# Cross-attention stage: the first batch's output projection spread over two steps, its layernorm one step later, the gated feed-forward's first product moved behind another product

**Profile.** How to read it: one execution, slowest core, us unless ns; L and a number is a source line. 1 busy time by engine, 2 the same in 40 slices (tenths; PEclk the granted TensorE clock), 3 DMA queues, 4 the chain that set the end, 5 groups by cost and what they waited for, 6 DMA issues and landing times.

```text
span 430.0 us, 7108 instructions
## 1 busy us (share of the span) xinstructions
PE 415.5 (97%) x2652; PEld 278.0 (65%) x2652; DVE 271.6 (63%) x502; ACT 246.8 (57%) x547; POOL 228.6 (53%) x245
## 2 busy tenths in 40 slices
PE   8999999999999999999999999999989999999997
PEld 5644664576655766555665685645759667766697
DVE  2777736686884768557767646813976765576454
ACT  3865555565557466466654424647763777577343
POOL 5689101037785699356654556669324756566010
PEclk9999999999999999999999999999999999999999
DMA  7700000000000100000000101000100100000001
GB/s 248 247 0 3 1 2 0 2 0 2 0 2 1 29 11 0 2 0 2 0 0 2 50 1 38 1 2 19 56 0 4 47 2 2 0 2 1 2 2 49
DMA packets 8146, 8.89 MB, mean 21 GB/s; under 512 B 561, under 2 KB 6385, under 8 KB 8113
## 3 DMA queue, kind: packets, MB, share of 16 engines
q1 hardware_dynamic: 8112, 8.45, 6.2%
HBM read 7.92 MB, written 0.52 MB: 20 GB/s over the span
## 4 chain that ended last, share of the span: by engine, by line
PE 84%; DVE 9%; ACT 4%; issue 2%; POOL 1%; POOLq 0%
PE PV L812 13%; PE ST L781 11%; PE ST L401 7%; PE M L758 4%; PE ST L783 4%; PE ST L932 3%; PE ST L858 3%; PE ST L734 2%; ACT PT L1581 2%; PE ST L904 2%; PE DEN L826 2%; PE ST L736 2%; PE M L845 2%; PE ST L960 2%; DVE maxw L1991 2%
## 5 line engine op out<-in xcount | busy, mean ns | idle before, releaser
L1949 DVE TENSOR_REDUCE maxw<-M 128x1 f32<-128x512 f32 x128 | 83.8, 687 | 35.1 <-PE M L758 34.8
L1363 POOL TENSOR_TENSOR psums<-psums,PT 128x1024 f32<-128x1024 f32 x32 | 76.4, 2389 | 2.5
L1359 POOL TENSOR_TENSOR psums<-PT 128x1024 f32<-128x1024 f32 x16 | 38.2, 2389 | 74.2 <-ACT PT L1534 74.1
L781 PE MATMUL ST<-R 64*128 64x512 f32 x384 | 71.8, 400 | 0.5 <-DVE R L1985 0.5
L812 PE MATMUL PV<-PT,V 128*64 128x512 f32 x256 | 58.7, 599 | 0.0
L781 PEld LDWEIGHTS ST<-R 64*128 64x128 f32 x384 | 46.6, 184 | 17.1 <-issue 11.5
L1382 POOL TENSOR_TENSOR PT<-PT,maxw 128x512 f32<-128x512 f32 x32 | 34.5, 1079 | 42.6 <-DVE maxw L1998 42.6
L758 PE MATMUL M<-R 64*128 64x512 f32 x128 | 55.8, 447 | 0.0
L1581 ACT ACTIVATE PT<-ST,maxw 128x154 f32<-128x154 f32 x92 | 34.5, 394 | 15.5 <-DVE maxw L1991 15.3
L1534 ACT ACTIVATE PT<-ST 128x512 f32<-128x512 f32 x64 | 34.5, 595 | 9.6 <-PE ST L783 9.5
L812 PEld LDWEIGHTS PV<-PT,V 128*64 128x64 f32 x256 | 16.9, 136 | 35.3 <-issue 35.2
(11 more groups left out here) (311 smaller groups left out, 892.4 us busy)
## 6 DMA issues: line engine op xcount, KB each, us to landing
Wo<-in_wo SPq DMA_DIRECT2D x2, 512.0 KB, 6.5
xnT<-in_xT SPq DMA_DIRECT2D x2, 256.0 KB, 3.6
psums<-in_sel SPq DMA_DIRECT2D x1, 512.0 KB, 5.0
X<-in_x SPq DMA_DIRECT2D x1, 512.0 KB, 7.0
w<-in_w SPq DMA_DIRECT2D x2, 256.0 KB, 7.3
PT<-in_wq SPq DMA_DIRECT2D x1, 512.0 KB, 8.3
PT<-in_wk SPq DMA_DIRECT2D x1, 512.0 KB, 8.7
PT<-in_wv SPq DMA_DIRECT2D x1, 512.0 KB, 8.6
```

Of the source, the lines that this page charges most:

```text
L781: return pe.matmul(u[:, h, :], R[head(h), g % 3, part_k, 1, k], R[head(h), g % 3, part_q, 0, :], start=(n == 0), stop=False)
L1359: ins = pool.tensor_tensor(u, p[:, 0], p[:, 1], ALU.add)
L1363: ins = pool.tensor_tensor(u, u, p[:, c], ALU.add)
L1949: dve.tensor_reduce(maxw[:, g % 2, 0, at:at + 1], take()[:, :], AX, ALU.max, negate=True).then_inc(m_free, 1)
```

**Old kernel.**

- median of three runs: 431.62 us
- the profiled execution: its time, its span: 431.77 us, 430.0 us
- TensorE busy over the span: 415.5 us (97%)
- VectorE, ScalarE, GpSimd busy: 63%, 57%, 53%
- TensorE busy in 358 to 370 us: 12.00 of 12.00 us
- TensorE busy in 370 to 382 us: 11.60 of 12.00 us
- TensorE busy in 382 to 394 us: 10.97 of 12.00 us; ScalarE 9.65, VectorE 8.63
- TensorE busy in 394 to 406 us: 11.65 of 12.00 us
- TensorE busy in 406 to 418 us: 12.00 of 12.00 us
- granted TensorE clock: 1.00 throughout

**Computes.**

```python
def _attn(xq, xc, Wq, Wk, Wv, Wo, bo):          # 16 heads of 64
    q, k, v = heads(xq @ Wq), heads(xc @ Wk), heads(xc @ Wv)
    attn = softmax(einsum('bnhd,bshd->bhns', q, k) * 64 ** -0.5)
    out = einsum('bhns,bshd->bnhd', attn, v).reshape(B, N, 1024)
    return out @ Wo + bo

def _geglu_ff(x, Wp, bp, Wf, bf):
    a, gate = split(x @ Wp + bp, 2)             # 512 features each
    return a * gelu(gate) @ Wf + bf

x = _L0_xattn_ref(x, ctx_768, ...)              # a cross-attention block with a feed-forward
x = _attn(_ln(x, g1, b1), _ln(x, g1, b1), Wq1, Wk1, Wv1, Wo1, bo1) + x
x = _attn(_ln(x, g2, b2), context, Wq2, Wk2, Wv2, Wo2, bo2) + x
x = _geglu_ff(_ln(x, g3, b3), Wp, bp, Wf, bf) + x
```

**Patch.** On TensorE, quad 5 gets pieces 0 and 1 of batch 0's output projection and quad 6 gets pieces 2 and 3, where quad 5 had all four. The turning over of batch 0's last layernorm (`turn3(3, 0)`) goes from the end of quad 6 to the end of quad 7, and with it the layernorm's work on GpSimd and ScalarE. Behind quad 7, quad 6's values come first, then `gated(0)`, and `gated(1)` stands behind all of quad 7's turns instead of between them. ScalarE and VectorE are reordered to match.

```diff
 TensorE, inside the loop over quads c
-                    if c == 5:
-                        piece_out(2, 0, 0)
+                    if c == 6:
+                        piece_out(2, 0, 2)
                     scores_q(c, 2)
                     if c > 1:
                         turn_q(c - 1, 2)
...
                     if c == 5:
-                        piece_out(2, 0, 1)
+                        piece_out(2, 0, 0)
+                    if c == 6:
+                        piece_out(2, 0, 3)
                     scores_q(c, 3)
                     turn_q(c - 1, 3, 4)
...
-                    if c == 6:
+                    if c == 7:
                         turn3(3, 0)
...
                     if c == 5:
-                        piece_out(2, 0, 2)
-                        piece_out(2, 0, 3)
+                        piece_out(2, 0, 1)
 TensorE, behind the loop
-            gated(0)
             weigh_q(QUADS - 2)
             turn_q(QUADS - 1, 0, 1)
+            gated(0)
+            turn_q(QUADS - 1, 2, 3, 4)
             gated(1)
-            turn_q(QUADS - 1, 2, 3, 4)
-            gated(2)
             weigh_q(QUADS - 1)
             loaded("wf")
+            gated(2)
             gated(3)
             out_last(0)
 GpSimd
-                if c == 6:
+                if c == 7:
                     normal(3, 0, X)
 ScalarE, inside the loop
-                    if c == 6:
+                    if c == 7:
                         root(3, 0)
-                    if c == 7:
-                        scale_features(3, 0)
 ScalarE, behind the loop
+            scale_features(3, 0)
             act.preload_act_table_set("gelu_and_others")
+            weighted_q(QUADS - 2)
             gate(0)
-            weighted_q(QUADS - 2)
             gate(1)
+            weighted_q(QUADS - 1)
             gate(2)
-            weighted_q(QUADS - 1)
             gate(3)
 VectorE, inside the loop: residual_piece follows the pieces
-                    if c == 7:
-                        trailing_features(3, 0)
...
 VectorE, behind the loop
             inverse_q(QUADS - 1, 3)
-            glu(0)
+            trailing_features(3, 0)
             read_turn(QUADS - 1, 0, 1, 2, 3, 4)
-            for n in range(1, 4):
+            for n in range(4):
                 glu(n)
```

More of the change, by code:

```diff
@@ L2120, in cross_attention @@
                         residual_piece(1, 1, 0)
-                    if c == 5:
-                        residual_piece(2, 0, 0)
+                    if c == 6:
+                        residual_piece(2, 0, 2)
                     maxima_q(c, 2)
@@ L2130, in cross_attention @@
                     if c == 5:
-                        residual_piece(2, 0, 1)
+                        residual_piece(2, 0, 0)
+                    if c == 6:
+                        residual_piece(2, 0, 3)
                     if c == 3:
@@ L2142, in cross_attention @@
                     if c == 5:
-                        residual_piece(2, 0, 2)
                         inverse_q(c, 3)
-                        residual_piece(2, 0, 3)
+                        residual_piece(2, 0, 1)
                     if c == 6:
```

**After the run.** Change in run time: +0.58%.

The kernel takes 433.87 us after the change (median of 4 runs, 433.45 to 434.24), against 431.4 us before (430.81 to 431.93). The ratio is 1.0058, with a 95% interval of 1.0042 to 1.0074: slower by about 2.5 us.

A forecast was written before the change was run, and what follows sets the result against it. The prediction took TensorE to bound this stretch, with 1.78 us of idle time at most to regain. It summed 1.03 us returned and about 0.3 us given back to 0.7 us net: 430.9 us, range 429.9 to 432.2 us.

The forecast's parts named there:

- no measurable change: Whole kernel: a time within 0.3% of the kernel before, chance 0.62; faster had 0.24, slower 0.14.
- The step that failed: Behind quad 7: layernorm passes and low part, about 2 us, run beside quad 6's 2.9 us values, so gated(0) finds them ready.
- The strongest way to the other side: Quads 5 and 7 lose fill, ScalarE's last exponentials come late, gated(0) waits over 2 us: 433.1 us; slower overall had 0.14.
- The small terms: TensorE's short waits from quad 6 on: 1.03 us returned, about 0.3 us given back.
- The wait of 0.40 us before the last turn made during quad 6: TensorE, quad 6's end: the moved pieces give VectorE time to copy, so this 0.40 us goes.
- The 0.40 us before the last turn made during quad 7: TensorE, end of quad 7: no new filler ahead of it, so this 0.40 us stays.
- At quad 5's values 0.32 us: Forecast says quad 7's values: 0.32 us wait for ScalarE's layernorm passes goes, less perhaps 0.2 us for the values' ring place.
- at quad 6's values 0.1 to 0.2 us: Behind quad 7: turn3's 0.5 us covers the last turned tile's copy instead of gated(0), short by 0.1 to 0.2 us.
- the 0.35 us at quad 7's own turns: TensorE, quad 7's turns: no new filler ahead of them, so this 0.35 us wait stays.
- net gain of 0.7 us: Whole kernel: 1.03 us of TensorE's waits returned, about 0.3 us given back, 0.7 us net.
- The bracketed waits: TensorE's five short idle times from quad 6 on, 1.78 us in all, taken as the most that reordering could return.

**Why the prediction was wrong.**

The prediction gave 430.9 us, with a range of 429.9 to 432.2 us, and called no measurable change the likeliest. The kernel took 433.87 us.

**The main cause.** The subtraction that writes the layernorm's low part on VectorE took 4.71 us instead of 0.66 us, since the change moved it into a run of GpSimd instructions, and TensorE stood idle for 2.85 us before `gated(0)`, GEGLU's first product. With GpSimd held still during the subtraction and nothing else altered, it took 0.69 us, the idle time vanished, and the kernel took 429.97 us: 1.35 us faster than the kernel before, which took 431.32 us beside it. The two profiled executions, with and without the delay, differ by 4.24 us (434.24 and 430.00 us): TensorE began `gated(0)` 3.06 us later (397.28 against 394.22 us), and from there to the last output projection it took 1.20 us more (11.76 against 10.56 us), at the lower clock for part of it. With GpSimd's run left as it is and one input of VectorE's instruction read from PSUM instead (which left the layernorm's shift out of the low part), it took 0.75 us and the kernel 429.96 us. With GpSimd's run 1.69 us shorter, the bias moved behind the subtraction, it took 3.07 us and the kernel 432.05 us.

**The step that failed** is "The layernorm's passes and its low part (about 2 us in all) run beside quad 6's values, 2.9 us on TensorE, so gated(0) should find them ready." The two ScalarE passes took 1.35 us as expected. The low part took 4.71 us. The 2 us fit its duration at the old place, 0.66 us, where GpSimd was idle when it began; what GpSimd does at the new place does not enter the prediction. GpSimd scales quad 7's tiles there and adds the last bias, 389.53 to 396.48 us without a gap. The change closed a gap in that run: GpSimd now does the layernorm's normalisation in front of quad 7's scalings (386.44 to 389.56 us), and the second and third of them follow each other at once, where GpSimd stood idle for 0.90 us between them before. The trace of the kernel before held the sign. Of its five such subtractions of 128x512 on line 1926, three ran beside GpSimd and took 1.17, 2.06 and 2.83 us, the other two 0.66 and 0.69 us; and TensorE waited 0.64 us for the one of 1.17 us.

**The strongest way to the other side** was the right wait for a wrong reason. It named `gated(0)` waiting over 2 us for the layernorm, at 433.1 us, because ScalarE would come late with the last exponentials. ScalarE was in time: its passes ended at 392.29 us, and with GpSimd held still they ended at about the same point and `gated(0)` had no wait. That 433.1 us lies near the 433.87 us measured is luck.

**The small terms.** The prediction added up short waits of TensorE that the new order takes away or brings. The wait of 0.40 us before the last turn made during quad 6 went, as predicted. The 0.40 us before the last turn made during quad 7 was predicted to stay; it went too. VectorE no longer makes the low part ahead of the copy that this turn waited for, which fits, though no run tried it alone. In its place the layernorm's turn waited 0.40 us for GpSimd's normalisation, a wait that the prediction did not have. At quad 5's values 0.32 us were to shrink to 0.2 us, and 0.31 us were left; at quad 6's values 0.1 to 0.2 us were to come, and 0.18 us came. With the subtraction free, the 0.35 us at quad 7's own turns stayed, as predicted.

**The size of the gain.** The prediction expected a net gain of 0.7 us. Without the delay the reordering gives 1.35 us by the medians, with an interval of 0.6 to 1.7 us that holds the 0.7 us. The profiled stretch is the closer measure: from quad 5's first turn to the last output projection it took 47.74 us before and 46.56 us with GpSimd held still, 1.18 us less, so the net of 0.7 us was too small. The bracketed waits account for 0.54 us of that (1.78 against 1.24 us). Part of the rest is that a wait costs more than its bracket: at the wait of 0.40 us before, two groups of four transposes began 1.00 us apart, where they begin 0.44 us apart without one, so 0.56 us were lost. The remainder was not traced to single rows.

**The clock.** Behind the idle time TensorE's granted clock fell to 0.50 for about 3.4 us in the profiled run. The two timed runs with a mean clock of 0.996 took 0.7 to 0.8 us more than the two with 1.000. When the wait was 1.21 us long, with the bias moved behind the subtraction, the profile showed 1.00 in the five windows of one microsecond from 396 to 401 us. As the mean clock was 1.000 in two of the four timed runs of the changed kernel too, this does not show that the shorter wait is what kept it up. The Trainium skill, in "TensorE: Matmul & The Clock Gate", part 1 (the HAM clock gate), says that the engine has two clocks, 1.2 and 2.4 GHz, and is put at the lower one after being idle. On the two levels the trace agrees: 0.50 for about 3.4 us, behind 2.85 us of idle time.

**What to carry to other kernels.**

When an instruction of VectorE moves, look at what GpSimd does at its new place, above all if both inputs of it lie in SBUF: here it had to let eight of GpSimd's instructions pass. Look too at how far the durations of one line spread in the trace at hand (0.66 to 2.83 us for the same subtraction before the change). If such an instruction feeds the bottleneck, hold GpSimd back for it with one wait: here that turned a loss of 2.5 us into a gain of 1.35 us. Reading one input from PSUM gave the same time, 429.96 us, in a kernel that left the layernorm's shift out of the low part. And when a chain is moved later, count its slack in every engine's timeline at the new place, not by durations from the old one.

**What the runs showed of the hardware.**

A VectorE subtraction of 128x512 float32 with two SBUF inputs ended 0.55 us behind the end of GpSimd's work in both kernels where it was held up on the way to `gated(0)`: 4.71 us beside the long run, 3.07 us beside the run without the bias. In the kernel before, VectorE and GpSimd met in the self-attention too, where it cost TensorE nothing that shows in its waits:

```profile
121.26 2.81 DVE L1931 TENSOR_TENSOR xl<-xnT,xh 128x512 fp32r<-128x512 f32 x1
```
```profile
121.17 2.35 POOL L1363 TENSOR_TENSOR psums<-psums,PT 128x1024 f32<-128x1024 f32 x1
```
```profile
123.60 2.73 POOL L1363 TENSOR_TENSOR psums<-psums,PT 128x1024 f32<-128x1024 f32 x1
```

These rows are of VectorE and twice of GpSimd, in the kernel before. GpSimd's second addition waits for its first to end and starts 0.08 us behind it. Into that seam VectorE got: it ended at 124.07 us, 0.55 us behind the first addition, and the second took 2.73 us instead of about 2.4 us. In the run after the change, where each GpSimd row overlaps the next, eight instructions in a row passed, the running one included, before VectorE got in.

A seam is not needed, though. In quad 3 of the kernel before, the subtraction of batch 1's layernorm met the two scalings of one tile, whose rows overlap by 0.04 us, and was let in between them. It ended 0.54 us behind the first, and the second took 0.81 us where it takes 0.36 us:

```profile
341.73 1.17 DVE L1926 TENSOR_TENSOR xl<-xnT,xh 128x512 fp32r<-128x512 f32 x1
```
```profile
341.32 1.04 POOL L1382 TENSOR_TENSOR PT<-PT,maxw 128x512 f32<-128x512 f32 x1 [1.22 <-DVE maxw L1998]
342.32 0.81 POOL L1383 TENSOR_TENSOR psums<-PT,maxw 128x104 f32<-128x104 f32 x1
```

There GpSimd had stood idle for 1.22 us ahead of the first scaling; in quad 7 it had worked without a gap since 386.44 us. It also works the other way round. After the change, VectorE's split of the weights began 0.16 us ahead of a scaling, and the scaling took 1.93 us where the others took 1.04 us:

```profile
381.61 1.19 DVE L1937 TENSOR_TENSOR Wk<-V,Wk 128x1024 fp32r<-128x1024 f32 x1
```
```profile
381.77 1.93 POOL L1383 TENSOR_TENSOR PT<-PT,maxw 128x512 f32<-128x512 f32 x1 [3.19 <-DVE maxw L1998]
```

The Trainium skill, in "SBUF — State Buffer", section "Who interferes with whom", says that a VectorE instruction with two SBUF inputs contends with a GpSimd instruction that reads SBUF, that one with at most one SBUF input, outside the two-port modes, does not, and that the first to issue holds the shared ports for the whole instruction while the other fully blocks. On the operands the runs agree: 4.71 us with two SBUF inputs, 0.75 us with one from PSUM. On the length they agree at 341.73 us, where VectorE was held for one scaling, and differ in quad 7, where it was held not for one GpSimd instruction, about 1 us, but for eight, over 4 us. The measurement decides. The overlap of GpSimd's rows is there in both places, so it alone does not decide whether VectorE gets in; what does stays open.
